# Interleaving the row scatters of the last two token groups with the output scatters of the first 32 expert tiles on GpSimd

**Profiler page.** How to read it: one execution, slowest core, us unless ns; L and a number is a source line. 1 busy time by engine, 2 the same in 40 slices (tenths; PEclk the granted TensorE clock), 3 DMA queues, 4 the chain that set the end, 5 groups by cost and what they waited for, 6 DMA issues and landing times.

```text
span 575.6 us, 11312 instructions
## 1 busy us (share of the span) xinstructions
PE 454.9 (79%) x3127; PEld 392.5 (68%) x3127; DVE 423.3 (74%) x1351; ACT 393.4 (68%) x956; POOL 318.5 (55%) x294
## 2 busy tenths in 40 slices
PE   4699687989889888830899999999999999995000
PEld 2467565766666666530799999999999999995000
DVE  5539666656767765635799999999989999993395
ACT  3447555556666564531599999999999999996462
POOL 0001656556666665675056666666666665886275
PEclk9859777777878777855799999999999999999555
DMA  4942101111111110111324322222222222220799
GB/s 129 315 130 81 39 33 44 35 38 40 38 45 39 43 39 33 44 56 47 86 71 122 90 76 76 75 76 80 76 75 77 79 84 69 73 57 11 258 365 252
DMA packets 56171, 50.33 MB, mean 87 GB/s; under 512 B 8441, under 2 KB 45733, under 8 KB 56112
## 3 DMA queue, kind: packets, MB, share of 16 engines
q1 hardware_dynamic: 46704, 32.22, 20.0%
q0 software_dynamic: 8640, 17.06, 8.8%
q10 hardware_dynamic: 768, 0.36, 0.2%
HBM read 27.16 MB, written 23.37 MB: 88 GB/s over the span
## 4 chain that ended last, share of the span: by engine, by line
PE 57%; ACT 13%; issue 8%; DVE 8%; another core or an unknown queue 7%; DMA 3%; SPq 1%; POOL 1%; POOLq 0%; DVEq 0%; ACTq 0%
PE bank L1176 10%; PE bank L1078 5%; PE bank L1180 5%; PE bank L1087 4%; ACT stage L571 4%; PE bank L1163 3%; PE bank L1165 3%; PE bank L1164 3%; PE bank L1027 3%; PE bank L1003 3%; PE bank L1189 2%; PE kv L1163 2%; PE bank L1151 2%; DVE bank L960 2%
## 5 line engine op out<-in xcount | busy, mean ns | idle before, releaser
L419 POOL DMA_INDIRECT y_rows<-hn,arena x142 | 158.8, 1118 | 101.3 <-ACT hn L589 60.4
L410 POOL DMA_INDIRECT routed<-rows,pos x128 | 138.4, 1081 | 134.4 <-DVE pos L757 100.0
L929 DVE TENSOR_TENSOR gl<-stage,gh 128x1024 fp32r<-128x1024 f32 x71 | 86.9, 1224 | 16.9 <-issue 13.2
L1176 PE MATMUL bank<-gh,W2s 128*128 128x256 f32 x568 | 81.8, 286 | 6.3 <-ACT hn L589 3.2
L1176 PEld LDWEIGHTS bank<-gh,W2s 128*128 128x128 f32 x568 | 72.5, 188 | 11.7 <-issue 11.6
L576 ACT ACTIVATE gh<-stage 128x1024 fp32r<-128x1024 f32 x71 | 75.4, 1062 | 2.2
L571 ACT ACTIVATE stage<-bank,bs 128x256 f32<-128x256 f32 x140 | 54.9, 475 | 14.9 <-PE bank L1165 14.9
L571 ACT ACTIVATE stage<-kv,bs 128x256 f32<-128x256 f32 x144 | 56.7, 479 | 10.0 <-PE kv L1165 9.9
L922 DVE CAST W2s<-W2hl 128x1024 fp32r x71 | 49.4, 696 | 6.4 <-issue 3.1
L939 DVE CAST W1s<-W1hl 128x1024 fp32r x71 | 48.5, 684 | 0.6 <-issue 0.6
L1180 PE MATMUL bank<-gl,W2s 128*128 128x256 f32 x284 | 45.7, 282 | 0.0
(11 more groups left out here) (185 smaller groups left out, 1146.8 us busy)
## 6 DMA issues: line engine op xcount, KB each, us to landing
arena<-routed SPq DMA_DIRECT2D x71, 132.0 KB
X<-in_L_attn_x SPq DMA_DIRECT2D x64, 64.0 KB, 2.1
rows<-y_rows SPq DMA_DIRECT2D x8, 512.0 KB, 7.2
stage<-y_rows SPq DMA_DIRECT2D x8, 512.0 KB, 6.6
out<-X SPq DMA_DIRECT2D x12, 256.0 KB, 6.2
y_rows<-hn,arena POOLq DMA_INDIRECT x142
W1hl<-in_L_ffn_W SPq DMA_DIRECT2D x2, 1024.0 KB, 6.8
routed<-rows,pos POOLq DMA_INDIRECT x128
```

Source lines behind the costliest of these rows:

```text
L410: pool.indirect_dma_start(routed, bass.IndirectOffsetOnAxis(pos[:, n % RB, k * BC + j:k * BC + j + 1], 0), rows[:, n % RB, k, j, :], None) ...
L419: pool.indirect_dma_start(y_rows, bass.IndirectOffsetOnAxis(tin[:, j.place, h, D:D + 1].bitcast(I32), 0), ysb[:, j.place % YSLOTS, h, :], ...
L929: dve.tensor_tensor(gl[:, b, :], g[:, b, :], gh[:, b, :].bitcast(F32), ALU.subtract).then_inc(S["gl_ready"], 1)
L1176: pe.matmul(y, W2s[:, b, f, i * D:(i + 1) * D], gh[:, b, f * TR:(f + 1) * TR], start=(f == 0 and i == 0), stop=False)
```

**Timings so far.**

| | before |
|---|---|
| time, median of 3 | 580.49 us (574.58 to 581.49) |
| time of the profiled execution | 577.85 us |
| its span | 575.6 us |
| TensorE busy | 454.9 us (79%) |
| VectorE busy | 423.3 us (74%) |
| ScalarE busy | 393.4 us (68%) |
| GpSimd busy | 318.5 us (55%) |

**Computes.**

```python
mod = (_silu(c) @ wmod).reshape(32, 6, 1, -1)
sa, ca, ga, sb, cb, gb = (mod[:, i] for i in range(6))
h = _layernorm(x) * (1 + ca) + sa
x = x + ga * attn(h)                      # scan over the sequence with a 32 x 32 state
h = _layernorm(x) * (1 + cb) + sb
# ffn(h): expert FFNs of width 512, the two best of 8
gate_probs = softmax(h @ Wg + bg)
topk_probs, topk_idx = top_k(gate_probs, 2); topk_probs /= sum(topk_probs)
y_e = gelu(h @ W1[e] + b1[e]) @ W2[e] + b2[e]
x = x + gb * sum_e weights_e * y_e
```

**Patch.** The eight row scatters of groups 14 and 15 (`LATE = 2`) no longer stand ahead of all output scatters. One of these 16 scatters now stands ahead of each pair of output tiles, for tiles 0 to 31. The waits for a group's rows and positions stand ahead of its first scatter, as before. The output scatters of these 32 tiles are written out instead of eight being written out and the rest run in a loop; tiles 32 to 63 stay in a loop of eight, tiles 64 to 70 behind it. No other engine's program is changed.

```diff
+LATE = 2
@@ gpsimd
-            for n in range(NG):
-                pool.wait_ge(S["pos_ready"], n + 1)
-                pool.wait_ge(S["h2_ready"], n + 1)
-                pool.wait_ge(S["h2_copied"], n + 1)
+            def put_rows(n, k, j):
+
+                if (k, j) == (0, 0):
+                    pool.wait_ge(S["pos_ready"], n + 1)
+                    pool.wait_ge(S["h2_ready"], n + 1)
+                    pool.wait_ge(S["h2_copied"], n + 1)
+                pool.indirect_dma_start(
+                    routed, bass.IndirectOffsetOnAxis(pos[:, n % RB, k * BC + j:k * BC + j + 1], 0),
+                    rows[:, n % RB, k, j, :], None).then_inc(rows_out[n % RB], 16)
+
+            for n in range(NG - LATE):
                 for k in range(2):
                     for j in range(BC):
-                        pool.indirect_dma_start(
-                            routed, bass.IndirectOffsetOnAxis(pos[:, n % RB, k * BC + j:k * BC + j + 1], 0),
-                            rows[:, n % RB, k, j, :], None).then_inc(rows_out[n % RB], 16)
+                        put_rows(n, k, j)
 
             def put_y(j):
...
-            run_steps(pool, NTILE, SLOTS, put_y)
+            for i in range(LATE * 2 * BC):
+                put_rows(NG - LATE + i // (2 * BC), i // BC % 2, i % BC)
+                for tile in (2 * i, 2 * i + 1):
+                    put_y(Step(tile // SLOTS, tile % SLOTS, SLOTS))
+            with pool.Fori(LATE * 4 * BC // SLOTS, NTILE // SLOTS) as turn:
+                for place in range(SLOTS):
+                    put_y(Step(turn, place, SLOTS))
+            for place in range(NTILE % SLOTS):
+                put_y(Step(NTILE // SLOTS, place, SLOTS))
```

**Forecast.** The prediction took the tiles to stay bound by TensorE. From 580.49 us it took 6.4 us for the seam and added 0.5 us of loss, giving 574.6 us, range 570.0 to 583.0 us.

**After the run.** New time over old: 1.0328, so slower.

The changed kernel takes 595.58 us (median of 10 runs, 589.97 to 602.26), the kernel before 578.37 us in the same measurements (median of 10). The ratio is 1.0328, with a 95% interval of 1.0272 to 1.0385. The profiled execution took 597.91 us with a span of 595.9 us.

A forecast was written before the change was run, and what follows sets the result against it.

The forecast's parts named there:

- The gain at the seam: Between token and expert stage: with one group 14 scatter left there, MAX8 and everything behind it start about 6.4 us earlier.
- they just fit, 0.5 us of loss: First 32 tiles: one 1.26 us scatter per two tiles fits GpSimd's 1.55 us of waiting; 0.5 us of loss booked.
- The rival: First 32 tiles: GpSimd lacks slack, four or five 3.41 us waits without a releaser appear; 592 us; slower by over 2%: 0.07.

**Why the prediction was wrong.**

**The main cause.** The 16 scatters cost 23.1 us in the expert stage (255.7 to 278.8 us) because, with them among the tiles, matmuls' completions reach ScalarE and VectorE several us late, and the tile pipeline has no slack for that: in one stall TensorE's semaphores came 3.94 to 8.58 us behind the drawn ends of their matmuls, in the kernel before at most 1.06 us in the whole stage. Three runs isolate the scatters as the cause. With the same 16 scatters sent ahead of tile 0 the kernel took 577.03 us, ratio 0.983 to the kernel before (0.972 to 0.995). With the same move and a GpSimd memset of 0.98 us, as long as a scatter, in the place of each it took 581.45 us, not distinguishable from the kernel before. With the late scatters ahead of tile 0 and 16 further ones, into a table that nothing reads, in those places it took 595.89 us, ratio 1.038, as slow as the changed kernel's 1.033. Between 290 and 410 us TensorE was busy for 118, 118 and 103 us in these three, and for 102 us in the changed kernel. Why scatters do this to TensorE's completions stays open.

**The gain at the seam: right in kind, a little too large.** The prediction held that eight back-to-back scatters of group 14 kept VectorE waiting for 6.61 us behind the last logits matmul, and booked 6.4 us. The wait went from 10.77 to 4.20 us and none of it was unexplained any more, but the first tile's transpose moved only from 273.5 to 268.5 us, 5.0 us, since VectorE's work ahead of this wait ended 1.9 us later in the profiled execution. With group 14's scatters back in their old place and only group 15 late, completions at the seam were late by 1.35 us at one step and 3.14 us at the next, 4.5 us together, against 0.04 and 0.03 us in the changed kernel. So those scatters account for most of the gain; that they alone made the whole 6.61 us is not shown.

**The step that failed: "they just fit, 0.5 us of loss".** The prediction compared GpSimd's time: 1.26 us for a scatter against 1.55 us of waiting in two tiles. The 1.55 us were read too high: each of the two waits holds the 0.30 us that stand behind any scatter, so they leave 0.95 us, less than the 1.26 us asked for. Over 290 to 410 us GpSimd's time beyond its scatters and these gaps is 120 - 75.47 - 70 x 0.30 = 23.5 us, 1.34 us in two tiles, against 1.118 + 0.30 = 1.42 us for a mean output scatter. So they did not quite fit, but GpSimd's time was not what cost: memsets as long as the scatters left it even less and the kernel was not distinguishable from the one before, and eight output buffers for four (ratio 1.032) brought nothing back. The term was mis-sized by 0.5 against 23.1 us, because it priced an operation only by its time on its own engine.

**The rival was the outcome, and had too small a chance.** The prediction named waits without a releaser among the tiles and priced them at four or five of 3.41 us, 592 us in all; the time was 595.6 us. It made them hang on GpSimd running out of slack and gave them 7%. Lack of slack costs nothing by itself, as the memsets show, but a GpSimd without slack scatters in rows: up to 20 at a time in the changed kernel, pairs in the kernel before up to 486 us. That the price of 3.41 us came close is partly luck: that wait was 1.97 us beyond its matmul's drawn end, and the changed kernel's waits without a releaser between 290 and 410 us run from 0.3 to 4.7 us. The kernel before already held the evidence: scatters of rows in the token stage go with VectorE waits without a releaser of 10.77 and 3.41 us, and the prediction itself used this pattern at the seam. In the whole token stage 17 of 20 such waits of ScalarE and VectorE ended 0.98 to 1.43 us behind the last scatter of a row of eight or sixteen. A pattern that was trusted for 6.4 us of gain where scatters were taken away had to be trusted as much where 16 were added.

**The range.** Its upper end of 583 us left no room for the pattern's return; the 17 us between its sum of 574.6 us and its rival's 592 us should have shown in it.

**What stays open.** Why further scatters delay TensorE's completions. The number of scatters is not all of it: the same number sent in rows of four instead of pairs gave a ratio of 1.018 against 0.983, though waits of that kind explain only a part there. The length of the rows is not all of it either: a row of 19 output scatters went by in the kernel before with TensorE busy for 30 of 30 us. In that row a scatter started every 1.66 us, in the changed kernel's first stall every 1.28 us; no run varied this alone. It is not the row length in bytes, nor the target table, nor mean traffic (79 GB/s with the 16 further scatters, 85 GB/s in the kernel before). A kernel with rows of eight would have told more, but lost its time to late tile loads. The Trainium skill's "DMA: Bandwidth & Descriptors", section "Latency and other measured facts", offers as an uncertain guess, for DMA engines 7 and 15 being slower than the others, that the 16 DMA engines fetch the descriptors of GpSimd's DMAs from SBUF over ports that these two use and make them busier. No run here shows that such crowding delays a matmul's completion.

**What to carry to other kernels.**

An indirect scatter on GpSimd is not priced by its time on GpSimd: in a stage where TensorE is 98% busy, sixteen more, one in two tiles, cost 1.4 us each in a pipeline that absorbed as many memsets of the same length without a loss that could be told from noise. Move late scatters to where TensorE and its consumers have little to lose; here, in one go behind the last group and ahead of the first tile, they kept the gain of the seam and gave back 5.1 us in the expert stage in place of 23.1 us (ratio 0.983, 0.972 to 0.995). When waits without a releaser follow an operation around in the trace, count them in the forecast wherever that operation is put.

**What the runs showed of the hardware.**

- TensorE's semaphore can come several us behind a matmul's drawn end, and its consumers with it: 310.33 us drawn, semaphore at 314.27 us, two waiting engines going on at 314.29 and 314.42 us. In the expert stage of the kernel before it came a median of 0.01 us and at most 1.06 us behind, in the token stage, where eight scatters go in a row for each group, up to 6.59 us.
- 16 scatters of 128 rows of 512 bytes, read by nobody, made the expert stage 20.7 us longer (281.5 against 260.8 us; ratio 1.038 against 0.983, 5.6%); rows of 528 bytes cost the same (ratio 1.040).
- 19 output scatters in a row, one starting every 1.66 us, left TensorE busy for 30 of 30 us.
- The granted clock was 0.97 of full speed between 290 and 410 us in the changed kernel and 1.00 before. It stood at the lower of its two levels from 317.0 to 323.8 us, behind a stretch of 4.69 us in which TensorE was idle. Most of the loss is idle time, 16.1 us of 120, not clock.
